# New stage orders on the four compute engines of a hybrid attention, time-mixing and feed-forward kernel

### What does this kernel compute?

```python
x = x + attn_a(_layernorm(x))        # linear attention, 16 heads
x = x + ffn(_layernorm(x))           # two layers, see below
x = x + attn_b(_layernorm(x))        # time mixing and a wkv recurrence over tokens
x = x + ffn(_layernorm(x))           # the same two layers again

def _layer(x, ...):                  # one of the two layers of ffn
    h = shift_token(x)
    q, k, v = split(h @ wqkv)        # 8 heads of 64
    q, k = rotary(l2norm(q) * qs, l2norm(k) * ksc)
    x = x + local_attention(q, k, v) @ wo     # window of 64 keys
    h = layernorm(shift_token(x)) * lg + lb
    a, g = split(h @ w1 + b1)
    return x + (a * gelu(g)) @ w2 + b2

def wkv7_step(S, rt, dt, kt, vt, at, bt):     # in attn_b, for every token
    sa = S @ at
    S = S * dt + outer(sa, bt) + outer(vt, kt)
    return S, S @ rt
```

### What does the change do?

The tuples of places are replaced on GpSimd, VectorE, ScalarE and TensorE, for the early and late layers, the mixing and the recurrence. The stages, their items, their waits' rules and all instructions stay; waits for PSUM banks are worked out anew from the new order. Some lists of the diff:

```diff
 TensorE
-                (s.item_of, (12, 18, 24, 33, 45, 53, 71, 84, 108, 119, 127, 134, 143, 156, 165, 172), early["sims"]),
-                (s.item_of, (0, 2, 4, 6, 8, 17, 36, 47, 83, 92, 98, 105, 115, 124, 138, 147), early["transpose_u"]),
-                (s.item_of, (11, 13, 19, 26, 35, 49, 64, 77, 102, 110, 117, 128, 141, 153, 161, 167), early["transpose_q"]),
+                (s.item_of, (15, 19, 25, 35, 43, 53, 69, 84, 110, 122, 129, 138, 146, 158, 166, 175), early["sims"]),
+                (s.item_of, (0, 2, 4, 7, 8, 11, 31, 50, 83, 93, 99, 108, 118, 123, 143, 151), early["transpose_u"]),
+                (s.item_of, (14, 18, 21, 27, 37, 48, 65, 76, 104, 112, 120, 130, 139, 153, 162, 168), early["transpose_q"]),
...
-                (later.group_of, (486, 496, 506, 554, 559, 560), late["down"]),
-                (later.group_of, (478, 488, 500, 548, 553, 557), late["up_gate"]),
-                (later.group_of, (483, 490, 502, 550, 556, 558), late["up_value"]),
+                (later.group_of, (484, 493, 503, 556, 559, 560), late["down"]),
+                (later.group_of, (476, 486, 498, 548, 553, 557), late["up_gate"]),
+                (later.group_of, (481, 488, 501, 550, 554, 558), late["up_value"]),
...
-            (R_OUTPUTS, (294, 338, 352, 438, 451), coef),
+            (R_OUTPUTS, (285, 317, 366, 528, 537), coef),
 VectorE
-                (s.item_of, (0, 1, 4, 5, 8, 22, 34, 44, 75, 87, 90, 95, 109, 113, 131, 137), early["hT"]),
-                (s.item_of, (2, 6, 10, 16, 23, 31, 49, 57, 85, 92, 98, 105, 117, 130, 139, 144), early["rotate"]),
+                (s.item_of, (0, 1, 4, 5, 6, 9, 32, 44, 76, 86, 90, 97, 105, 116, 132, 139), early["hT"]),
+                (s.item_of, (2, 7, 11, 17, 23, 33, 48, 56, 85, 92, 98, 104, 114, 126, 138, 146), early["rotate"]),
 ScalarE
-                (s.group_of, (58, 67, 75, 93, 152, 156, 157, 158), early["gelu"]),
-                (s.item_of, (10, 22, 32, 41, 48, 56, 68, 71, 92, 102, 104, 111, 117, 134, 139, 150), early["exps_0"]),
+                (s.group_of, (59, 69, 78, 96, 154, 158, 159, 160), early["gelu"]),
+                (s.item_of, (10, 24, 34, 37, 49, 53, 70, 74, 98, 101, 107, 120, 128, 138, 143, 152), early["exps_0"]),
-                (halves, (175, 199), mixing["softplus_decay"]),
-                (halves, (182, 202), mixing["root_decay"])] + r.scalar(act, act_wait))
+                (halves, (177, 201), mixing["softplus_decay"]),
+                (halves, (180, 221), mixing["root_decay"])] + r.scalar(act, act_wait))
```

More of the change, by code:

```diff
@@ L2351, in vector @@
         return [
[L2352 to L2365, removed]
@@ L2380, in vector @@
-            (R_OUTPUTS, (405, 426, 433, 442, 454), residual),
-            (R_OUTPUTS, (409, 432, 438, 446, 461), normalise)]
+            (range(1), (214,), first_exponents),
+            (R_TILES, (225, 226, 257, 280, 287, 327, 384, 418), from_start),
+            (R_TILES, (267, 269, 298, 319, 344, 367, 401, 409), factor(1)),
+            (R_TILES, (285, 310, 333, 358, 377, 400, 421, 438), chunk_parts),
+            (R_TILES, (233, 244, 260, 292, 313, 339, 362, 386), accumulate(0)),
+            (R_TILES, (272, 276, 302, 325, 354, 373, 406, 414), factor(2)),
@@ L2668, in _ @@
             run([
[L2669 to L2678, removed]
-                (later.item_of, (212, 217, 219, 228, 233, 250, 255, 257, 263, 267), late["clamp"]),
@@ L2694, in _ @@
-                (range(1), (214,), zero_value)] + r.gpsimd(pool, pool_wait))
+                (s.item_of, (9, 15, 23, 29, 32, 35, 48, 49, 68, 72, 75, 81, 85, 95, 96, 103), early["scale_probs_0"]),
+                (s.item_of, (10, 18, 20, 28, 31, 38, 46, 50, 65, 71, 78, 80, 87, 93, 100, 101), early["scale_probs_1"]),
+                (s.item_of, (0, 3, 7, 11, 16, 22, 26, 37, 53, 57, 60, 66, 73, 77, 86, 88), early["clamp"]),
+                (s.item_of, (1, 4, 6, 12, 14, 21, 33, 40, 51, 56, 62, 67, 70, 79, 84, 90), early["rotated_sum"]),
@@ new lines, in _ @@
+                (s.item_of, (2, 5, 8, 13, 19, 24, 34, 42, 54, 59, 64, 69, 74, 82, 89, 91), early["scale_qk"]),
+                (s.group_of, (25, 39, 44, 55, 83, 98, 105, 108), early["low"]),
+                (s.group_of, (30, 41, 45, 58, 99, 104, 109, 110), early["rstd"]),
+                (s.group_of, (27, 43, 47, 63, 94, 111, 112, 113), early["add_bias"]),
+                (later.item_of, (223, 227, 231, 236, 240, 259, 263, 270, 273, 278), late["scale_probs_0"]),
+                (later.item_of, (222, 224, 233, 235, 238, 264, 268, 272, 274, 276), late["scale_probs_1"]),
@@ new lines, in _ @@
+                (units, (114, 115, 116, 120), mixing["unit_rstd"]),
+                (units, (102, 239, 261, 271), mixing["unit_consts"]),
+                (units, (117, 122, 125, 134), mixing["add_x_0"]),
+                (units, (119, 121, 126, 147), mixing["add_x_1"]),
+                (units, (61, 123, 128, 140), mixing["add_x_2"]),
+                (units, (124, 127, 152, 158), mixing["norm_diagonal"]),
+                (range(3), (106, 107, 118), mixing["recurrence_zeros"]),
+                (range(1), (182,), zero_edge),
@@ L2696, in _ @@
+                (range(1), (210,), zero_key),
+                (range(1), (221,), zero_value)] + r.gpsimd(pool, pool_wait))
         @block.vector
@@ new lines, in _ @@
+                (s.item_of, (12, 22, 30, 34, 40, 50, 70, 77, 102, 110, 119, 131, 136, 147, 150, 161), early["mask_and_max_0"]),
+                (s.item_of, (14, 21, 24, 38, 42, 54, 65, 80, 101, 113, 123, 129, 134, 149, 157, 159), early["mask_and_max_1"]),
+                (s.item_of, (16, 26, 37, 46, 52, 57, 79, 81, 112, 118, 125, 135, 142, 155, 156, 166), early["invert_sums_0"]),
+                (s.item_of, (18, 28, 31, 45, 49, 59, 73, 84, 107, 120, 128, 133, 140, 152, 160, 163), early["invert_sums_1"]),
@@ new lines, in _ @@
+                (s.item_of, (3, 8, 13, 19, 29, 35, 39, 58, 87, 93, 100, 108, 121, 124, 141, 144), early["sum_squares"]),
+                (s.item_of, (2, 7, 11, 17, 23, 33, 48, 56, 85, 92, 98, 104, 114, 126, 138, 146), early["rotate"]),
+                (s.item_of, (10, 15, 20, 27, 36, 47, 61, 72, 95, 106, 111, 122, 130, 143, 148, 153), early["kT"]),
+                (s.item_of, (25, 41, 53, 60, 67, 71, 89, 91, 127, 137, 145, 151, 154, 164, 168, 173), early["update"]),
+                (s.group_of, (43, 63, 74, 96, 158, 167, 172, 175), early["stats"]),
@@ new lines, in _ @@
+                (s.group_of, (51, 64, 78, 99, 162, 169, 174, 179), early["normalise"]),
+                (s.group_of, (55, 69, 82, 103, 165, 170, 176, 181), early["hnT"]),
+                (s.group_of, (62, 75, 88, 109, 171, 177, 182, 186), early["gate"]),
+                (s.group_of, (68, 83, 94, 115, 178, 183, 187, 191), early["output"]),
+                (later.item_of, (415, 435, 440, 458, 466, 499, 502, 508, 512, 520), late["hT"]),
+                (later.item_of, (454, 463, 470, 480, 487, 519, 522, 534, 535, 543), late["mask_and_max_0"]),
@@ new lines, in _ @@
+                (later.group_of, (498, 506, 514, 562, 565, 568), late["output"]),
+                (later.group_of, (66, 117, 564, 566, 567, 569), late["finish"]),
+                (units, (180, 185, 190, 195), mixing["sum_and_stats"]),
+                (units, (184, 188, 193, 198), mixing["unit_normalise"]),
+                (units, (189, 192, 200, 211), mixing["differences"]),
+                (units, (194, 199, 204, 216), mixing["mixed_0"]),
+                (units, (196, 202, 207, 218), mixing["mixed_1"]),
@@ L2746, in _ @@
+                (units, (197, 203, 209, 222), mixing["mixed_2"]),
+                (units, (201, 206, 215, 236), mixing["decay_input"]),
+                (units, (205, 212, 224, 249), mixing["key_norms"]),
+                (units, (208, 217, 259, 266), mixing["keys_normalised"]),
+                (halves, (210, 246), mixing["log_decay"]),
+                (halves, (213, 248), mixing["summed_decay"]),
+                (halves, (219, 291), mixing["decayed_keys"])] + r.vector(dve, dve_wait))
         @block.sync
@@ L2810, in _ @@
-                (halves, (175, 199), mixing["softplus_decay"]),
-                (halves, (182, 202), mixing["root_decay"])] + r.scalar(act, act_wait))
+                (s.item_of, (21, 30, 42, 51, 56, 65, 77, 81, 102, 111, 119, 125, 134, 146, 150, 155), early["pT_0"]),
+                (s.item_of, (19, 31, 41, 50, 57, 64, 73, 82, 103, 110, 121, 124, 135, 145, 151, 156), early["pT_1"]),
+                (s.item_of, (0, 5, 7, 12, 18, 27, 38, 54, 75, 85, 87, 94, 100, 108, 122, 129), early["squares"]),
@@ new lines, in _ @@
+                (s.item_of, (23, 36, 46, 55, 61, 68, 80, 84, 106, 117, 127, 133, 139, 148, 153, 157), early["oT"]),
+                (s.item_of, (9, 13, 16, 26, 35, 48, 60, 67, 86, 93, 97, 105, 115, 130, 137, 142), early["qT"]),
+                (s.item_of, (3, 8, 11, 20, 28, 39, 44, 62, 83, 89, 92, 99, 109, 116, 131, 132), early["norms"]),
```

(56 more changed lines are left out.)

283 lines of the change are left out of this document (112 added, 171 removed).

### Where does the old version spend its time?

How to read it: one execution, slowest core, us unless ns; L and a number is a source line. 1 busy time by engine, 2 the same in 40 slices (tenths; PEclk the granted TensorE clock), 3 DMA queues, 4 the chain that set the end, 5 groups by cost and what they waited for, 6 DMA issues and landing times.

```text
span 523.0 us, 14449 instructions; the slowest of 8 cores (516.2 to 523.0 us)
## 1 busy us (share of the span) xinstructions
PE 436.1 (83%) x5626; PEld 317.8 (61%) x5626; DVE 394.4 (75%) x1089; ACT 311.8 (60%) x921; POOL 303.3 (58%) x415
## 2 busy tenths in 40 slices
PE   1937477999998899999899778888987799878896
PEld 0636234678775666888566456667654477645785
DVE  3353569997769998849868778997788986689845
ACT  0330037898874898862268874584442897368961
POOL 2613568769266579725335976841576784069740
PEclk9966779999999999999999556999998999999999
DMA  7940011010001000200000000000000110000000
GB/s 221 301 135 1 0 27 35 23 41 18 16 2 41 22 22 21 53 1 1 1 0 2 1 2 4 4 3 6 4 1 13 30 42 13 20 21 23 21 11 26
DMA packets 11124, 16.12 MB, mean 31 GB/s; under 512 B 2352, under 2 KB 6320, under 8 KB 10928
## 3 DMA queue, kind: packets, MB, share of 16 engines
q1 hardware_dynamic: 11056, 15.20, 10.7%
HBM read 8.57 MB, written 0.33 MB: 17 GB/s over the span
## 4 chain that ended last, share of the span: by engine, by line
PE 48%; DVE 26%; issue 6%; ACT 6%; POOL 3%; POOLq 0%; DVEq 0%; ACTq 0%
PE bank L809 7%; PE bank L920 4%; PE bank L887 4%; PE bank L846 3%; PE bank L902 3%; PE bank L789 3%; DVE logits L540 3%; DVE rot_c L588 3%; DVE neg_max L545 2%; ACT sq L705 2%; PE bank L819 2%; PE bank L854 2%; PE bank L880 2%; PE bank L2526 2%; DVE ss L570 2%
## 5 line engine op out<-in xcount | busy, mean ns | idle before, releaser
L755 ACT ACTIVATE probs<-logits,neg_max 128x128 f32<-128x128 f32 x208 | 80.9, 395 | 2.6 <-DVE neg_max L545 2.5
L472 POOL TENSOR_TENSOR rot_c<-rot_c,rot_s 128x1024 f32<-128x1024 f32 x26 | 61.4, 2362 | 17.8 <-DVE rot_s L590 17.8
L455 POOL TENSOR_TENSOR probs<-probs,sums 128x512 f32<-128x512 f32 x52 | 53.7, 1042 | 22.4 <-DVE sums L557 22.3
L809 PE MATMUL bank<-wqkv,hT 128*128 128x512 f32 x104 | 56.9, 674 | 8.1 <-DVE rot_s L590 5.9
L478 POOL TENSOR_TENSOR rot_c<-rot_c,rnorm 128x1024 f32<-128x1024 f32 x26 | 49.5, 1905 | 10.5 <-ACT rnorm L734 9.7
L705 ACT ACTIVATE sq<-bank 128x1024 f32<-128x1024 f32 x26 | 26.5, 1020 | 43.7 <-PE bank L809 43.6
L920 PE MATMUL bank<-hnT,w 128*128 128x256 f32 (+1 forms) x168 | 38.6, 369 | 3.5 <-DVE rot_s L590 2.6
L755 ACT ACTIVATION_READ_ACCUMULATOR probs<-logits,neg_max 128x1 f32 x208 | 40.0, 193 | 0.0
L540 DVE TENSOR_TENSOR logits<-bank,mask 128x512 f32<-128x512 f32 x52 | 35.4, 680 | 4.3 <-PE bank L902 3.9
L545 DVE TENSOR_REDUCE neg_max<-logits 128x4 f32<-128x512 f32 x52 | 35.7, 686 | 1.8
L809 PEld LDWEIGHTS bank<-wqkv,hT 128*128 128x128 f32 x104 | 19.9, 210 | 27.6 <-issue 17.9
(11 more groups left out here) (297 smaller groups left out, 1136.5 us busy)
## 6 DMA issues: line engine op xcount, KB each, us to landing
v<-v SPq DMA_DIRECT2D x48, 128.0 KB, 2.3
wqkv<-in_wqkv_dram SPq DMA_DIRECT2D x1, 1536.0 KB, 13.9
rope_raw<-in_rope_dram SPq DMA_DIRECT2D x1, 1024.0 KB, 8.4
w<-in_w_dram SPq DMA_DIRECT2D x1, 682.0 KB, 13.0
a_x<-in_x_own_dram SPq DMA_DIRECT2D x2, 256.0 KB, 4.3
x_res<-in_x_ring_dram SPq DMA_DIRECT2D x1, 512.0 KB, 9.6
wo<-in_wo_dram SPq DMA_DIRECT2D x1, 512.0 KB, 14.8
a_weights<-in_a_w_dram SPq DMA_DIRECT2D x1, 448.0 KB, 4.6
```

The costliest lines, as they stand in the source:

```text
L455: nc.gpsimd.tensor_tensor(f.probs[:, g % 4, heads], f.probs[:, g % 4, heads], f.sums[:, g % 4, 1, heads].unsqueeze(2).to_broadcast([P, H / ...
L472: nc.gpsimd.tensor_tensor(f.rot_c[:, g % 2], f.rot_c[:, g % 2], f.rot_s[:, g % 2], ALU.add).then_inc(sem["rot_summed"], 1)
L755: last = nc.scalar.activation(f.probs[:, g % 4, h, :], f.logits[:, g % 2, h, :], ACT.Exp, bias=f.neg_max[:, g % 4, h:h + 1], accum_out=f.s ...
L809: last = nc.tensor.matmul(mem.bank12[:, a * 512:(a + 1) * 512], f.hT[:, c0:c0 + P], mem.wqkv[:, s.layer(g), a * 512:(a + 1) * 512], start= ...
```

### What were the times without the change?

| | before |
|---|---|
| time, median of 3 runs | 524.95 us (524.09 to 524.98) |
| profiled execution, its own time | 524.83 us |
| its span, slowest core (core 4) | 523.0 us |
| spans of the 8 cores | 516.2 to 523.0 us |
| PE (TensorE matmul) busy | 436.1 us, 83% |
| DVE (VectorE) busy | 394.4 us, 75% |
| ACT (ScalarE) busy | 311.8 us, 60% |
| POOL (GpSimd) busy | 303.3 us, 58% |
| chain that ended last | PE 48%, DVE 26%, ACT 6%, issue 6%, POOL 3% |
| mean granted TensorE clock, core 4 | 0.934 |

### What was expected?

Only TensorE idle time behind the first 60 us, at most 58.4 us, could be won. Gains of 2.5, 1.5 and 0.7 us (4.7 us) less 1.2 us for new waits took 525.0 to 521.5 us, range 515 to 528.5 us.

### Faster or slower?

The edit saved 2.8% of the run time.

| | before | after |
|---|---|---|
| time, median of 4 runs | 524.81 us | 510.46 us |
| profiled execution, its own time | 524.83 us | 510.61 us |
| its span, slowest core | 523.0 us (core 4) | 508.7 us (core 0) |
| spans of the 8 cores | 516.2 to 523.0 us | 504.6 to 508.7 us |
| PE busy on that core | 436.1 us | 430.2 us |

The ratio is 0.9722, with a 95% interval of 0.9703 to 0.9742: 14.4 us less, and four times the 3.5 us that were forecast. All ratios leave out runs in which the cores of one die ran at a lower clock than the others.

What follows compares the result with a forecast made beforehand.

Steps and rivals of the forecast that it cites:

- The size of the idle time won: Behind the first 60 us: at most 58.4 us of TensorE idle time could come back; 4.7 us won, less 1.2 us.
- three loose stretches: 50 us from 300 and two stretches from 450 us to the end, plus 30 us from 60: a tenth, 2.5 us.
- 1.5 us from the rest: Idle time outside the loose stretches, 26 us said to be spread over 280 us: 1.5 us of it won.
- 1.2 us for new waits: Taken back from the 4.7 us of summed gains for waits the new order would add.
- It can win or lose only idle time: Whole kernel: every instruction is kept and only each engine's queue order changes, so only idle time can change.
- TensorE's busy time of 404.6 us: From 60 us to the end, 463 us long: TensorE's work there, leaving at most 58.4 us to win.
- the number of table switches stays: ScalarE: table loads follow the order of its gelu, softplus and tanh blocks; no change in their number was expected.
- The exchange of an up-value block with a down block: Kernel end: up-value ahead of down starts the gelu product about 1.3 us earlier; only a 0.7 us wait is won.
- The first 60 us: Stage ahead of the reordered lists, TensorE busy 31.54 us: said to stay as it was.
- The slower side: Whole kernel: a slower result, given a chance of 0.27; the strongest way there ended at 530 us.
- The way to 530 us: Spread part: a block placed too early holds its queue; idle there rises from 26 us by a fifth, nothing won elsewhere.

### Why was the prediction wrong in size?

**The cause of the outcome.** The change made the kernel 2.8% faster (524.8 to 510.5 us). Of the 11.4 us by which the median core fell, 9.2 came in the middle, the stretch from the first copy of the mixing to the last state of the recurrence: 147.8 us before, 138.6 us after. With only the mixing, recurrence and late layers in their new order, this stretch took 137.6 us as the median of the cores in the one execution that was profiled, and 138.8 us on the cores that spent as long at half clock (a granted clock of one half, 1.2 GHz) as the changed kernel's median core, 20.5 us, so the gain belongs to the orders of that part. One piece of it was found: GpSimd and ScalarE get to the exponents of the recurrence's tile 1 before they turn to additions and gates that still wait for VectorE and TensorE, and tile 1's exponentials end 6.3 us earlier. With this one piece put late in the changed kernel, VectorE waited 9.2 us for it, the middle was back at 148.0 us and the time went from 510.5 to 519.5 us; there the piece was 5.6 us later than in the kernel before, so the 9 us are more than a plain undoing. It was not enough alone: in the old order the same piece moved early, with exponentials 3.5 us earlier, gave no gain (ratio 1.0058), because TensorE then waited for other results. Which of VectorE's and TensorE's moves make it usable was not separated.

**The size of the idle time won was the step that failed.** The prediction took a tenth of the idle time of three loose stretches (25.3 us, so 2.5 us), 1.5 us from the rest and 0.7 us at the end, less 1.2 us for new waits: 3.5 us. TensorE's idle time fell by 8.4 us, on the slowest cores (86.9 to 78.5 us) and as the median of all (86.0 to 77.6 us): 4.1 us in the middle (19.9 to 15.8 us), 2.3 us between the first 60 us and the middle, and 2.1 us in the late layers. A share of idle time has no link to what an order does. A better reading was in the trace before: from 250 to 300 us GpSimd waited 19.6 us in 7 waits, up to 5.9 us, at additions for VectorE, and most inputs of tile 1's exponentials stood behind those in an in-order queue. I had looked at TensorE's waits, which name only the last link (2.7 us for a copy on ScalarE). The trace shows the block, not its price: only 1.7 of the 19.6 us are waits of the two additions among tile 1's exponents, the rest stand further ahead in the same queue. One number of that working was wrong too and changed nothing: the remaining 26 us of idle time lie over 463 - 153 = 310 us and not 280 us.

**"It can win or lose only idle time" was wrong in the middle, and over the whole span nearly right by luck.** I held TensorE's busy time of 404.6 us behind the first 60 us to be fixed because the instructions are. I had seen the granted clock of 0.76 from 300 to 350 us and taken it as given. In the middle the cores had run for 33.5 us (median) at half clock, nearly all of it in one piece between about 288 and 324 us on every core. Around its start TensorE had waited, 0.73 us at 287 us and 2.66 us at 290 us on core 0. With the new order 20.5 us at half clock were left there, in two to four pieces, and TensorE's busy time in the middle fell from 127.8 to 122.7 us. What this is worth in length is an estimate: cores of one and the same run differ by 0.27 us of length for each microsecond at half clock, so 13.0 us less of it would be 3.5 us of the 9.2, and the other 5.7 us waits. Clock alone does not make the gain: with the piece moved early in the old order, three cores had the same 20.5 us at half clock and took 146.2 to 147.7 us for the middle. Outside the middle the clock took most of it back: half clock went from 22.2 to 27.3 us ahead of it and from 1.7 to 5.9 us behind it, so that the whole span has 57.4 and 56.1 us, and the median core's busy time fell by 1.8 us only. The 5.9 us between the two slowest cores are mostly a poor clock of the slowest core before (69.2 us at half clock). The Trainium skill's page "TensorE: Matmul & The Clock Gate" puts the penalty, in its section Terms, at about the throttled time times (1 - K/N), where K/N is the granted share of the clock. By this, 13.0 us at half clock would be an estimated 6.5 us. The slope of 0.27 between cores is about half of that, and the measurement decides.

**The table loads: read wrongly, but harmless.** I wrote that the change keeps every instruction and that the number of table switches stays. It fell from 27 to 23. The two `root_decay` functions had stood behind tanh functions, and each made an extra load there; tile 1's exponentials, which now run while the table of tile 0's is still loaded, save the other two. ScalarE's busy time fell by 5.3 us for the four. That the cause lay there was the strongest rival after the result, and it fell: four loads added to the changed kernel cost 0.9 us, less than the intervals. Leaving out four loads in the kernel before, by three moves on ScalarE, gave a ratio of 1.0048, but those moves put tile 1's exponentials over 1 us later as well. The Trainium skill's page "ScalarE: Activation LUTs" gives, in its section What ACT_TABLE_LOAD costs, about 1283 ns for a load and 1380 ns for a drain with it. The trace agrees with the first (1283 ns for each of them) and shows no drain: in 17 of the 23 cases after the change, the next function started 0.01 us behind the load.

**The end of the kernel was about right.** The exchange of an up-value block with a down block was to win 0.7 us. The time from one product with gelu to the next went from 4.9 to 3.9 us, 1.0 us, and TensorE's wait of 0.69 us there is gone. What reached the end of the kernel was not measured alone: the late layers as a whole took 124.1 and 123.6 us, with 1.7 and 5.9 us at half clock.

**The early part was about right.** The first 60 us were to stay. The stage ahead of the reordered lists did not gain; its 60.3 and 61.8 us differ with the clock, 0.86 and 0.81. The early layers gained 4.2 us, 3 us of it at equal half clock, of which I had no separate forecast. With their new order alone the middle began at 247.1 us on core 0, as before, so most of that is not in their new order by itself.

**The slower side did not come.** The way to 530 us was a block placed too early, which waits for its producer and holds all behind it. In the changed kernel there was no block that waited so early in a queue that it undid the gain. It does exist: the piece moved early in the old order met just this, with a wait of 4.7 us on GpSimd.

### What carries over to other kernels?

When a change only reorders queues, look for the stage that everything behind it needs, and for what stands ahead of it on each in-order engine, the little used ones too. The wait total of GpSimd (19.6 us) showed the block; the busy shares and TensorE's own waits didn't. Don't take TensorE's busy time in a stage as fixed either: here 13.0 us at half clock went away in the middle, an estimated 3.5 us, and 9 us came up elsewhere. And compare several cores and executions before you explain a microsecond: the slowest core's busy time said 5.9 us, the median core's 1.8 us. Test an ordering cause by undoing it in the new kernel as well as by doing it alone in the old one: here the first cost 9 us and the second gave nothing. Then check how far the piece itself moved: it went 5.6 us past its old place in the first and only 3.5 of 6.3 us in the second, so the two tell that its place matters in the new order and was no gain alone in the old one, but not its share of the gain.

### What did the runs show of the hardware?

- A table load took 1.283 us of ScalarE each time, and the next function followed at once: in the changed kernel a load at 277.26 us was followed by the exponentials at 278.56 us. Nothing more shows at it, and four loads more cost the kernel 0.9 us.

```profile
277.26 1.28 ACT L90 ACT_TABLE_LOAD   x1
...
278.56 0.60 ACT L2027 ACTIVATE b_e_out<-b_e_in 128x480 f32<-128x480 f32 x1
```

- The same program on cores of one chip, in one execution, was between 6.8 and 20.5 us at half clock in the same stretch (the kernel with the new middle), and the lengths differed by 3.7 us. The spread between cores is thus partly clock, and the metric takes the worst of them: the slowest core's distance from the median went from 5.3 to 2.4 us, which is 2.9 us of the gain between the two profiles. In other executions of the kernel before this distance was 1.5 to 6.5 us.
- At the same half-clock time, 20.5 us, the same 2555 matmuls took 138.1 to 138.7 us in one order and 146.2 to 147.7 us in another: the granted clock alone does not tell the length of a stretch.
